# Moving the semaphore increment of an FFN1 step onto the first FFN2 matmul behind it

### What does this kernel compute?

```python
h = bit_linear(x, w1)                                  # 1024 -> 4096   (FFN1)
h = depthwise_conv1d(h.transpose(0, 2, 1), conv_w, conv_b)   # 3 taps along the tokens
h = h.transpose(0, 2, 1)
h = jax.nn.silu(h)
return bit_linear(h, w2)                               # 4096 -> 1024   (FFN2)
...
x = x + attn_ref(xn, ...) + ffn_ref(xn, ...)           # xn = layernorm(x)
```

### What does the change do?

The increment of t_f1 is taken off the last matmul of an FFN1 step and put on the first FFN2 matmul behind it, in every step that has both (46 to 511). Steps without an FFN2 behind them keep it. Instructions, their order and all waits stay as they are.

```diff
-    def pe_f1(e, k):
+    def pe_f1(e, k, told_by_f2=False):
...
-        i.then_inc(t_f1, 1)
-
-    def pe_f2(e, v):
+        if not told_by_f2:
+            i.then_inc(t_f1, 1)
+
+    def pe_f2(e, v, tells_f1=False):
...
         for hc in (2 * u, 2 * u + 1):
             lhs = n2T[:, (s * HC + hc) * 128:(s * HC + hc + 1) * 128]
-            e.matmul(b0[:, 0:512], lhs, q2[:, hc * D:hc * D + 512],
-                     start=(hc == 0), stop=(hc == HC - 1))
+            i = e.matmul(b0[:, 0:512], lhs, q2[:, hc * D:hc * D + 512],
+                         start=(hc == 0), stop=(hc == HC - 1))
+            if tells_f1 and hc == 2 * u:
+                i.then_inc(t_f1, 1)
...
+            v = k - HC - LAG
             if 6 <= k < STEPS:
-                pe_f1(e, k)
-            v = k - HC - LAG
+                pe_f1(e, k, v >= 0)
             if v >= 0:
-                pe_f2(e, v)
+                pe_f2(e, v, k < STEPS)
```

### Where does the old version spend its time?

The page is one execution under the profiler, slowest core; times in us unless marked ns, Lnnn a source line. Parts: engine busy times, 40 slices in busy tenths (PEclk is TensorE's granted clock), DMA queues, the critical chain, the costliest instruction groups (busy, mean ns, idle before and its releaser), DMA issues.

```text
span 1545.7 us, 29810 instructions; the slowest of 8 cores (1527.7 to 1545.7 us)
## 1 busy us (share of the span) xinstructions
PE 1390.1 (90%) x9447; PEld 832.7 (54%) x9447; DVE 1135.1 (73%) x2038; ACT 884.8 (57%) x1256; POOL 419.2 (27%) x502
## 2 busy tenths in 40 slices
PE   0558999998899986799999999999999999999998
PEld 0224444444444444466666666666666666666653
DVE  5445556776677537788888888888888888888883
ACT  1576655677787636555555556555555555555540
POOL 2111111121111000224324324323333333333335
PEclk9878999999999999999999999999999999999999
DMA  9998766477666421112322222232232232132132
GB/s 284 262 254 277 274 221 230 147 222 226 225 206 226 142 70 53 18 42 56 75 64 56 70 70 56 69 70 56 63 76 56 54 86 56 45 94 56 42 83 82
DMA packets 123513, 186.08 MB, mean 120 GB/s; under 512 B 76368, under 2 KB 76384, under 8 KB 123360
## 3 DMA queue, kind: packets, MB, share of 16 engines
q1 hardware_dynamic: 97776, 95.09, 19.5%
q10 hardware_dynamic: 20608, 71.31, 15.9%
q0 software_dynamic: 4976, 17.79, 6.7%
HBM read 141.05 MB, written 43.11 MB: 119 GB/s over the span
## 4 chain that ended last, share of the span: by engine, by line
PE 52%; DVE 18%; issue 10%; DMA 7%; ACT 7%; SPq 4%; DVEq 1%; ACTq 1%; POOL 0%; POOLq 0%
PE bk L490 16%; PE bk L507 8%; DVE tapA L912 6%; PE bk L509 5%; PE bk L433 5%; PE bk L434 4%; PE bk L473 4%; PE bk L474 4%; PE bT L509 3%; DVE mx L931 3%; DVE n2T L965 3%; DMA stg<-fw1t 3%; DMA stg<-fw2t 2%; ACT tapA L647 2%; SPq L246 2%
## 5 line engine op out<-in xcount | busy, mean ns | idle before, releaser
L490 PE MATMUL bk<-nTw,q 128*128 128x258 bf16 x4096 | 543.0, 274 | 20.9 <-DVE y L916 19.4
L490 PEld LDWEIGHTS bk<-nTw,q 128*128 128x128 fp8e4 x4096 | 396.9, 98 | 180.9 <-issue 30.8
L647 ACT ACTIVATE tapA<-bk,cb_c,cw_c 128x256 f32<-128x256 f32 x512 | 288.1, 565 | 338.1 <-PE bk L490 251.1
L507 PE MATMUL bk<-q,n2T 128*128 128x512 fp8e4 x1024 | 387.2, 378 | 19.2 <-DVE n2T L965 18.1
L912 DVE SCALAR_TENSOR_TENSOR tapA<-bk,cw_c,tapA 128x256 f32<-128x256 f32 x512 | 245.4, 479 | 87.8 <-ACT tapA L647 83.4
L916 DVE SCALAR_TENSOR_TENSOR y<-bk,cw_c,tapA 128x256 f32<-128x256 f32 x512 | 247.5, 483 | 63.9 <-DVE tapA L912 24.0
L390 POOL TENSOR_TENSOR qt<-h2a,s2b 128x1024 f32<-128x1024 f32 x64 | 151.4, 2371 | 409.0 <-DVE n2T L965 212.0
L390 POOL TENSOR_TENSOR qt<-h2b,s2b 128x1024 f32<-128x1024 f32 x64 | 152.8, 2397 | 275.3 <-DVE n2T L965 188.5
L433 PE MATMUL bk<-W1s,xnT 128*128 128x512 bf16 x528 | 212.3, 402 | 0.0
L434 PE MATMUL bk<-W1s,xnT 128*128 128x512 bf16 x528 | 210.6, 399 | 0.0
L509 PE MATMUL bk<-q,n2T 128*128 128x512 fp8e4 x512 | 194.2, 379 | 0.0
(11 more groups left out here) (109 smaller groups left out, 1512.2 us busy)
## 6 DMA issues: line engine op xcount, KB each, us to landing
stg<-fw1t ACTq DMA_DIRECT2D x64, 512.0 KB, 6.3
stg<-fw2t ACTq DMA_DIRECT2D x64, 512.0 KB, 5.2
xr<-xin SPq DMA_DIRECT2D x33, 512.0 KB, 7.8
scr_r<-rt SPq DMA_DIRECT2D x32, 512.0 KB, 5.9
ro<-scr_r SPq DMA_DIRECT2D x32, 512.0 KB, 3.4
ro<-xin POOLq DMA_DIRECT2D x32, 512.0 KB, 5.5
out<-ro SPq DMA_DIRECT2D x32, 512.0 KB, 3.2
scr_n<-nT SPq DMA_DIRECT2D x33, 256.0 KB, 5.4
```

Source lines behind the costliest of these rows:

```text
L490: i = e.matmul(bank[:, 0:258], q1[:, kc * HID + hc * 128:kc * HID + (hc + 1) * 128], nTw[:, o:o + 258], start=(kc == 0), stop=(kc == KC - 1))
L507: e.matmul(b0[:, 0:512], lhs, q2[:, hc * D:hc * D + 512], start=(hc == 0), stop=(hc == HC - 1))
L647: e.activation(tapA[:, (k % 3) * WIN:(k % 3 + 1) * WIN], bank[:, 1:1 + WIN], Act.Identity, bias=cbc[:, hc:hc + 1], scale=cwc[:, hc * 3 + 1 ...
```

### What were the times without the change?

| | |
|---|---|
| median of 3 runs | 1546.41 us (1544.37 to 1549.29) |
| profiled execution, its own time | 1547.44 us |
| its span, slowest core (core 3) | 1545.7 us (cores 1527.7 to 1545.7) |
| busy, share of the span: TensorE / VectorE / ScalarE / GpSimd | 90% / 73% / 57% / 27% |
| TensorE busy from 700 to 1500 us | 782.6 of 800 us |
| VectorE busy from 700 to 1500 us | 676.8 of 800 us |
| granted TensorE clock from 700 to 1500 us | 1.00 |
| first and last start of FFN1 matmuls | 557.8 and 1495.0 us |
| first and last start of FFN2 matmuls | 643.0 and 1540.5 us |

### What was predicted before the run?

TensorE was taken to set the pace, losing time only through n2T waits: 9.5 us, 2 us and about 1 us, two thirds of the sum taken, about 8 us. Forecast 1554 us, range 1546 to 1567 us.

### Faster or slower?

Run time stayed within half a per cent, up by 0.49%.

With the increment moved the kernel takes 1554.50 us (median of seven executions, 1551.05 to 1558.36) against 1546.41 us (1544.37 to 1549.29): a ratio of 1.0049, with a 95% interval of 1.0033 to 1.0066. It is slower by 8 us, of which the interval leaves 5 to 10. The prediction said 1554 us. In some executions, whatever the kernel, one die shows a lower granted clock and the time is longer; every ratio here leaves them out.

The account below looks back on a forecast made before the run.

Parts of the forecast that it names:

- TensorE sets the pace, and the loss comes in through n2T.: From 700 to 1500 us TensorE idles little beyond FFN2's 16.4 us waiting for n2T; only delay reaching n2T lengthens the time.
- 103 us of delay in all, most of it lands in idle time.: ScalarE's tapA released 0.22 us later in 466 steps, 103 us; VectorE waits for ScalarE only 110 times, 54.7 us.
- The size of the step, 0.22 us: Signal releasing tapA moves from FFN1's group end at 1105.50 to the first FFN2 matmul's end at 1105.72, about 0.22 us later.
- 43 waits lengthen by 0.22 us each, 9.5 us; the other roundings, just in time, add 2 us; the steps outside 1 us; two thirds of the sum.: TensorE's n2T waits: 43 lengthened, 9.5 us; some of 67 other roundings, 2; steps outside the stretch, 1; about 8 taken.
- Some waits are set by the long maximum and may not grow.: Some of TensorE's 43 n2T waits are set by VectorE's maximum (2.84 us), begun before, and may not lengthen.
- VectorE's queue swallows the delay, 1547 us: VectorE's queue of taps, maximum and rounding sets all n2T waits; time stays at 1547 us; chance of within 0.3%: 0.26.

### Why was the prediction right, and where its sum was not?

**The main cause.** The signal that frees ScalarE's tapA comes 0.22 us later in 466 steps (1.43 us behind FFN1's start instead of 1.21), and this reaches TensorE from two of a window's 32 steps alone. From step 30 it passes through VectorE's taps, maximum and outputs to the rounding that FFN2 awaits at step 2 of the next window; from step 8 it passes through VectorE's taps and rounding to the end of two scalings of GpSimd, to the end of VectorE's long maximum, and to the rounding that FFN2 awaits at step 14. (Steps are counted within a window; a wait is FFN2's start less FFN1's start of the same step, less the 0.90 us where nothing waits.) With the signal late in steps 8 and 30 only, FFN2's waits at steps 2 and 14 grew from 0.23 and 0.55 us to 0.45 and 0.75 us, as with the whole change, and the kernel took 1.0045 of before (1.0016 to 1.0073; whole change 1.0049). With it late in all steps but these two, the waits were those of before and the ratio was 1.0000 (0.9982 to 1.0018). Late in step 8 alone, steps 100 to 505 took 2.7 us more, in step 30 alone 2.6 us, and with the whole change 5.2 us (6.1 us from step 46 to the end).

**"TensorE sets the pace, and the loss comes in through n2T."** Right. By the distances between starts, FFN2's waits from 700 to 1500 us rose from 24.3 to 29.6 us, and in this stretch FFN1 waited for no bank in either kernel. (The waits that the profile lists, 16.4 and 21.0 us, leave out what bears no mark.) That the wait for tapA itself tells little is shown by the run with the signal late in all but steps 8 and 30: VectorE waited 68.4 us for tapA instead of 54.7, at no cost.

**"103 us of delay in all, most of it lands in idle time."** Right, and more so than I thought: 6 us arrived, by the traces.

**The size of the step, 0.22 us.** Right. It is the time in which one FFN2 matmul of 512 columns follows the next (0.215 us), and the two waits of a window that grew did so by 0.22 and 0.20 us (medians).

**"43 waits lengthen by 0.22 us each, 9.5 us; the other roundings, just in time, add 2 us; the steps outside 1 us; two thirds of the sum."** Here the sum was mis-sized, and only its discount kept it near. From 700 to 1500 us there are 54 waits, four in each of 13 to 14 windows, and two of the four did not grow: of the 9.5 us for this stretch 5.3 us came, by the distances between starts. The 2 us for roundings that were just in time came to nothing, as no step without a wait got one; the listed count rose from 43 to 54 because the wait at step 2, 0.23 us, had borne no mark before in all windows but one. Over all, 15 waits at step 2 (the last of them behind the last FFN1 step) and 14 at step 14 hang on a signal that moved, 29 x 0.21 = 6.1 us; 28 of them grew, and the first at step 14, 0.75 us already before, stayed. The traces show 6.1 us from step 46 to the end. The 8 us of the medians have an interval of 5 to 10 us, so that they bear out 6 and 8 alike; that I named 8 and 8 was measured is in part luck.

**"Some waits are set by the long maximum and may not grow."** Wrong as to which. The wait behind the long maximum, at step 14, is one of the two that grew. The maximum takes 2.84 us because it meets GpSimd's scalings, and ends 1.08 us after them; the scalings end 4.53 us after VectorE's rounding of step 8; and that rounding follows step 8's tapA. I had read its 2.84 us as a fixed cost that hides the signal, when it was a wait for a third engine whose work the signal moves. The waits that did not grow are those at steps 6 and 18, 0.35 and 0.57 us in both kernels. By the traces they follow on the waits at steps 2 and 14 through work of GpSimd and VectorE that moves along with TensorE: from the end of the rounding of step 0 to that of step 4, and from that of step 12 to that of step 16, it is 7.61 us before and 7.61 us with the change (medians), though the signals between them are late. No run tried this by itself.

**The rival, "VectorE's queue swallows the delay, 1547 us".** It holds for 437 of the 466 steps, which cost nothing, and fails for the 29 others. A price of the increment itself, where it stands on an FFN2 matmul, is excluded too: with one more increment there and the signal in its old place, the time from step 46 to the end was 904.2 us (before 904.3) and the kernel 1.0012 of before (0.9993 to 1.0031).

**How far the slack reaches.** It is not a constant. With the signal on the third FFN2 matmul, 0.65 us late instead of 0.22, the kernel took 1.0188 of before, 29 us: the waits at steps 6 and 18 grew by 0.39 and 0.31 us, and FFN1 of step 14 waited 0.44 us for its bank. The roundings that steps 6 and 18 await then ended 8.00 and 7.93 us after the ones ahead of them, instead of 7.61 us.

### What carries over to other kernels?

Here a signal that came 0.22 us later cost its lateness once for every wait of the pacing engine whose chain begins at that signal, not once for every signal, and at 0.65 us further chains ran out of slack and joined. To find such waits, lay one period of the schedule out step by step, find the waits of the pacing engine, and follow each back to where its chain last met an idle engine. The count of waits in a profile is a poor measure of how many there are, as short ones bore no mark here (0.23 us); the distance between two starts on the pacing engine shows them. An instruction that takes longer than its like (2.84 us against 1.22) may be a wait in disguise, as it was here, and then what it waits for belongs to the chain.

### What did the runs show of the hardware?

VectorE's maximum of two 128x1024 f32 tensors in SBUF takes 1.215 us (median of the 52 that meet no scaling of GpSimd). Where GpSimd's tensor_tensor on SBUF is under way when it begins and has 0.16 us or more to go, it ends 1.08 us behind GpSimd's end, however early it began: 0.61 us to go made it 1.70 us, 1.76 us to go 2.84 us. So it did not share: but for 0.13 us, all its work came behind the scaling's end. The Trainium skill has this in "SBUF — State Buffer", section "Who interferes with whom": a VectorE instruction with two SBUF inputs contends with a GpSimd instruction that reads SBUF, and the port pair that they share is an exclusive lock. The trace agrees. Of VectorE's 2-port modes, which it says tensor_scalar can enter, the same section says that whoever issues first has the shared pair for the whole instruction and the other fully blocks. The trace agrees with that too, if VectorE's rounding (tensor_scalar, f32 to bf16, 0.68 us) runs in such a mode, which no run here shows by itself: GpSimd's two scalings, begun while the rounding is under way, end 4.53 us behind the rounding's end (standard deviation under 0.02 us), and 4.89 us behind their own start with one of 0.09 us.

The change also moved this contention. VectorE's other maxima took 1228 ns in the mean instead of 1368 (700 to 1500 us), because those at steps 2 and 18 now begin later and meet less of a scaling (1.70 us became 1.25 us); the time so freed did not reach the end, since such a maximum ends 1.08 us after the scaling in either case.

An increment more on a matmul cost nothing measurable here: 466 of them left the distance from matmul to matmul at 0.215 us and the time from step 46 to the end at 904.2 us (before 904.3).
